# Twenty-one sign tiles of heads 1, 4 and 7 made in the projection stage, kept in DRAM and read back into the sign buffer

### Which function is being tuned?

```python
h = jnp.einsum('ni,hif->hnf', x, W)
s1 = jnp.einsum('hnf,hf->hn', h, a1)
s2 = jnp.einsum('hnf,hf->hn', h, a2)
scores = jax.nn.leaky_relu(s1[:, :, None] + s2[:, None, :], negative_slope=0.2)
scores = jnp.where(adj[None] > 0, scores, -9e15)
att = jax.nn.softmax(scores, axis=-1)
out = jnp.einsum('hnm,hmf->hnf', att, h)          # then heads side by side
return _layernorm(x + jax.nn.elu(out), axis=-1)
```

### What was edited?

Seven groups (g 0 to 6) of each of heads 1, 4 and 7 are "kept" steps, 21 in all. The fourth sign tile of each of these steps is made by ScalarE during the first stage, at column tiles 16 to 25 (14 of them) and 27 to 36 (7). It is put into rows 1 and 2 of the `pos` ring, stored to DRAM (98 KB each), and read into the sign buffer when its step comes. For that, the rows of s1 of the three heads are broadcast into ring rows that are not yet used (3 loads of 384 KB), and s1 is turned and stored three tiles earlier. VectorE waits for the stores before it writes masks 1 and 2 over these places. In a kept step VectorE makes no sign tile, but for g 3 and 6, where it makes one as before; ScalarE makes three, or two in those steps. SyncE's loop of the second stage goes by steps and issues the reads.

```diff
+    KEPT_HEADS, KEPT_GROUPS = (1, 4, 7), 7
+    KEPT = len(KEPT_HEADS) * KEPT_GROUPS
     def dve_tiles(s):
+        if is_kept(s):
+            return 1 if s % GROUPS % 3 == 0 and s % GROUPS else 0
         return 0 if s < RING + SIGNS else 1
...
-            S1_AT = S1_GROUPS * G + 6
-            EARLY_AT, EARLY_EVERY = S1_AT + 12, 4
+            S1_AT = S1_GROUPS * G + 3
+            EARLY_AT, EARLY_EVERY = S1_AT + 15, 4
+            KEPT_AT = 16
...
+            kept_row = (neg[:, 3], pos[:, 3], neg[:, 2])
+            kept_tiles = pos[:, 1:3].rearrange("p r t n -> p (r t) n").bitcast(i8)
+            def kept_tile(k):
+                return KEPT_AT + k * 5 // 7 if k < 14 else EARLY_AT + 1 + (k - 14) * 3 // 2
+            def kept_place(k):
+                return k % (2 * G) if k < 14 else G + k % G
...
                     for m in range(TPC * c - SPILL_LAG, TPC * c - SPILL_LAG + TPC):
                         if SPILL_FROM <= m < SPILL_TO:
                             spill(m)
-                    if c == S1_AT // TPC + 4:
+                    for k in range(KEPT):
+                        if c == (kept_tile(k) + 7) // TPC:
+                            g, i = divmod(k, len(KEPT_HEADS))
+                            sp.wait_ge(kept_made, k + 1)
+                            sp.dma_start(kept_signs[g, i], kept_tiles[:, kept_place(k), :]).then_inc(kept_stored[kept_place(k)], 16)
+                    if c == S1_AT // TPC + 3:
                         sp.wait_ge(s1_copied, 1)
...
+                    if c == S1_AT // TPC + 4:
+                        sp.wait_ge(s1_stored, 16)
+                        for h, row in zip(KEPT_HEADS, kept_row):
+                            sp.dma_start(row.rearrange("p t n -> p (t n)").bitcast(f32), s1_rows[h:h + 1, :].broadcast_to([P, R])) \
+                                .then_inc(kept_row_loaded, 16)
...
+                    if is_kept(s):
+                        h, g = divmod(s, GROUPS)
+                        sp.wait_ge(pos_ready, s - SIGNS + 1)
+                        sp.dma_start(sign[:, s % SIGNS, G - 1, :], kept_signs[g, KEPT_HEADS.index(h)]).then_inc(sign_loaded[s % SIGNS], 16)
...
-                    for t in range(dve_tiles(s), G):
+                    for t in range(dve_tiles(s), G - is_kept(s)):
                         sign_tile(s, t)
...
+                def keep_sign(k):
+                    g, i = divmod(k, len(KEPT_HEADS))
...
+                    act.wait_ge(s2_ready, g + 1)
+                    if kept_before(k):
+                        act.wait_ge(kept_stored[kept_place(k)], 16 * kept_before(k))
+                    nc.scalar.activation(kept_tiles[:, kept_place(k), :], kept_row[i]..., ACT.Sign,
+                                         bias=s2p[:, 0, g * G + G - 1, KEPT_HEADS[i]:KEPT_HEADS[i] + 1]).then_inc(kept_made, 1)
...
                     if s >= RING:
                         dve.wait_ge(masks_used, s - RING + 1)
+                    if 1 <= s <= 2:
+                        dve.wait_ge(kept_made, (14, KEPT)[s - 1])
+                        for i in range((s - 1) * G, s * G):
+                            dve.wait_ge(kept_stored[i], 16 * sum(1 for k in range(KEPT) if kept_place(k) == i))
+                    if is_kept(s):
+                        dve.wait_ge(sign_loaded[s % SIGNS], 16 * kept_loads(s))
```

More of the change, by code:

```diff
@@ L60, in build, with is_kept @@
     FLOOR, TINY, HUGE = 2.0 ** -18, 1.0e-30, 1.0e30
+    KEPT_HEADS, KEPT_GROUPS = (1, 4, 7), 7
+    KEPT = len(KEPT_HEADS) * KEPT_GROUPS
+    def is_kept(s):
+        return s // GROUPS in KEPT_HEADS and s % GROUPS < KEPT_GROUPS
     def dve_tiles(s):
+        if is_kept(s):
+            return 1 if s % GROUPS % 3 == 0 and s % GROUPS else 0
         return 0 if s < RING + SIGNS else 1
@@ L67, in build @@
     weighed_rows = nc.dram_tensor("weighed_rows", [SPILL_TO - SPILL_FROM, P, H * F1], f32, kind="Internal").ap()
+    kept_signs = nc.dram_tensor("kept_signs", [KEPT_GROUPS, len(KEPT_HEADS), P, R], i8, kind="Internal").ap()
     f_s_rows = nc.dram_tensor("f_s_rows", [2 * H, N], f32, kind="Internal").ap()
@@ L188, in build @@
             sign_act, sign_dve = sem("sign_act"), sem("sign_dve")
+            kept_row_loaded, kept_made = sem("kept_row_loaded"), sem("kept_made")
+            kept_stored = [sem(f"kept_stored{i}") for i in range(2 * G)]
+            sign_loaded = [sem(f"sign_loaded{i}") for i in range(SIGNS)]
             pos_ready, masks_ready, masks_used = sem("pos_ready"), sem("masks_ready"), sem("masks_used")
@@ L212, in bytes_made, with kept_before, kept_loads @@
                 return 0 if m < XS else (min(m, 28) - XS + 1) * 27 // 20 + max(m - 28, 0) * 3 // 4
+            kept_row = (neg[:, 3], pos[:, 3], neg[:, 2])
[4 more added lines that the diff above has]
+                return k % (2 * G) if k < 14 else G + k % G
+            def kept_before(k):
+                return sum(1 for n in range(k) if kept_place(n) == kept_place(k))
+            def kept_loads(s):
+                return sum(1 for n in range(s % SIGNS, s + 1, SIGNS) if is_kept(n))
             def early(m):
@@ L303, in _ @@
                             spill(m)
-                    if c == S1_AT // TPC + 4:
+                    for k in range(KEPT):
[4 more added lines that the diff above has]
+                    if c == S1_AT // TPC + 3:
                         sp.wait_ge(s1_copied, 1)
                         sp.dma_start(s1_rows.rearrange("h (j p) -> (h j) p", p=P), s1_t[:]).then_inc(s1_stored, 16)
+                    if c == S1_AT // TPC + 4:
[3 more added lines that the diff above has]
+                                .then_inc(kept_row_loaded, 16)
                     if c == S1_AT // TPC + 6:
-                        sp.wait_ge(s1_stored, 16)
                         load_row(0)
@@ L320, in _ @@
                 load_row(1)
[L321 to L324, removed]
+                for s in range(1, STEPS):
+                    if s % GROUPS == 2 and GROUPS < s < (H - 1) * GROUPS:
+                        load_row(s // GROUPS + 1)
+                    if is_kept(s):
+                        h, g = divmod(s, GROUPS)
+                        sp.wait_ge(pos_ready, s - SIGNS + 1)
+                        sp.dma_start(sign[:, s % SIGNS, G - 1, :], kept_signs[g, KEPT_HEADS.index(h)]).then_inc(sign_loaded[s % SIGNS], 16)
+                    u = (s + 11) // UPS
+                    if s % UPS and SPILL_TO // UT <= u < UNITS and is_spilled(u):
+                        load_unit(u)
+                    if s == 3 * GROUPS + 6:
                         sp.wait_ge(masks_used, 2 * GROUPS)
@@ L327, in _ @@
                             sp.dma_start(z[:, j], x_own[j * P:(j + 1) * P, :].rearrange("p (h f) -> p h f", f=F)).then_inc(own_loaded, 16)
-                    if is_spilled(u):
-                        load_unit(u)
                 for half, tiles in enumerate(ROW_HALVES):
@@ L428, in sign_tile @@
                                                 bias=s2p[:, 0, g * G + t, h:h + 1])
-                    if t == G - 1:
+                    if t == G - 1 - is_kept(s):
                         last.then_inc(sign_act, 1)
+                def keep_sign(k):
+                    g, i = divmod(k, len(KEPT_HEADS))
+                    if k == 0:
+                        act.wait_ge(kept_row_loaded, 16 * len(KEPT_HEADS))
+                    act.wait_ge(s2_ready, g + 1)
+                    if kept_before(k):
+                        act.wait_ge(kept_stored[kept_place(k)], 16 * kept_before(k))
+                    nc.scalar.activation(kept_tiles[:, kept_place(k), :], kept_row[i].rearrange("p t n -> p (t n)").bitcast(f32), ACT.Sign,
+                                         bias=s2p[:, 0, g * G + G - 1, KEPT_HEADS[i]:KEPT_HEADS[i] + 1]).then_inc(kept_made, 1)
                 def high_pos(u):
@@ L476, in _ @@
                         nc.scalar.copy(s1_t[:], psum[0:H * J, S1_BANK, 0:P]).then_inc(s1_copied, 1)
+                    for k in range(KEPT):
+                        if kept_tile(k) == m:
+                            keep_sign(k)
                     s, t = early(m)
```

### Where does the old version spend its time?

One profiled execution on the slowest core, in us unless ns is written; L12 is line 12 of the kernel. 1 busy time (PEld: TensorE's weight loads), 2 busy tenths in 40 slices (PEclk: granted clock), 3 DMA queues, 4 the chain that ended last, 5 costly groups with the idle time before them and its releaser, 6 DMA issues. The chain is left out here.

```text
span 449.9 us, 13421 instructions; the slowest of 8 cores (446.2 to 449.9 us)
## 1 busy us (share of the span) xinstructions
PE 405.7 (90%) x5569; PEld 330.2 (73%) x5569; DVE 415.8 (92%) x716; ACT 346.8 (77%) x513; POOL 26.6 (6%) x33
## 2 busy tenths in 40 slices
PE   3879999999999979999999999999999999999800
PEld 0334444444444579999999999999999999999800
DVE  3789999899997999999999999999999999999890
ACT  4134554668876569999999999999999999999320
POOL 0000000000000000020020020020020020030010
PEclk9989999999999999999999999999999999999965
DMA  7777899988995452311281211211211212000003
GB/s 178 221 234 234 277 297 311 301 275 293 303 311 166 156 118 40 60 27 25 62 166 27 60 27 26 62 25 27 62 26 25 62 25 51 3 1 4 1 5 143
DMA packets 47972, 53.07 MB, mean 118 GB/s; under 512 B 33008, under 2 KB 33056, under 8 KB 47904
## 3 DMA queue, kind: packets, MB, share of 16 engines
q1 hardware_dynamic: 47904, 52.13, 40.4%
HBM read 44.14 MB, written 7.99 MB: 116 GB/s over the span
## 5 line engine op out<-in xcount | busy, mean ns | idle before, releaser
L427 ACT ACTIVATE sign<-s_b,s2p 128x768 int8<-128x768 f32 x294 | 250.5, 929 | 5.3 <-DVE pos L576 5.2
L907 PE MATMUL psum<-ring,pos 128*128 128x130 f16 x2304 | 163.6, 220 | 7.2 <-DVE neg L589 3.8
L907 PE MATMUL psum<-vn,neg 128*128 128x130 f16 x2304 | 162.5, 220 | 0.0
L907 PEld LDWEIGHTS psum<-ring,pos 128*128 128x128 fp8e4 x2304 | 139.7, 97 | 9.5 <-issue 8.7
L861 PE MATMUL psum<-w_hl,ring 128*128 128x512 f16 x576 | 136.0, 388 | 11.2 <-DVE ring L506 9.7
L907 PEld LDWEIGHTS psum<-vn,neg 128*128 128x128 fp8e4 x2304 | 138.8, 98 | 0.0
L861 PEld LDWEIGHTS psum<-w_hl,ring 128*128 128x128 f16 x576 | 53.8, 99 | 73.5 <-ACT ring L389 9.6
L576 DVE SCALAR_TENSOR_TENSOR pos<-sign,near 128x768 uint32<-128x768 uint32 x96 | 91.4, 952 | 0.7 <-ACT sign L427 0.7
L409 ACT ACTIVATE vn<-big 128x520 f16<-128x520 f32 x48 | 31.1, 648 | 40.6 <-DVE big L539 40.5
L557 DVE TENSOR_SCALAR sign<-s_b,s2p 128x768 uint8<-128x768 f32 x90 | 55.7, 619 | 0.0
L589 DVE TENSOR_SCALAR neg<-pos 128x1536 uint32<-128x1536 uint32 x46 | 43.8, 953 | 0.1
(11 more groups left out here) (69 smaller groups left out, 163.9 us busy)
## 6 DMA issues: line engine op xcount, KB each, us to landing
vn<-in_x_c SPq DMA_DIRECT2D x24, 512.0 KB, 6.8
work<-in_adj_t SPq DMA_DIRECT2D x20, 384.0 KB, 6.3
adj_more<-in_adj_t SPq DMA_DIRECT2D x18, 384.0 KB, 6.9
weighed_rows<-big SPq DMA_DIRECT2D x24, 260.0 KB, 6.0
big<-weighed_rows SPq DMA_DIRECT2D x24, 260.0 KB, 3.9
s_b<-in_adj_t SPq DMA_DIRECT2D x10, 384.0 KB, 6.9
s_b<-s_rows SPq DMA_DIRECT2D x8, 384.0 KB, 4.1
vn<-in_x_own SPq DMA_DIRECT2D x6, 256.0 KB, 5.4
```

The costliest lines, as they stand in the source:

```text
L427: last = nc.scalar.activation(sign[:, s % SIGNS, t, :], s1_b[:, h % 2, :], ACT.Sign, bias=s2p[:, 0, g * G + t, h:h + 1])
L907: last = nc.tensor.matmul(acc_of(h, j, side), mask[:, s % RING, t, j * P:(j + 1) * P].bitcast(f8), values, start=first and j == rows[0], s ...
```

### What were the times without the change?

| | before |
|---|---|
| time, median of 3 runs | 453.73 us (453.3 to 454.44) |
| profiled execution, its own time | 453.12 us |
| its span, slowest core | 449.9 us |
| VectorE (DVE) busy | 415.8 us, 92% |
| TensorE matmul (PE) busy | 405.7 us, 90% |
| ScalarE (ACT) busy | 346.8 us, 77% |
| DMA moved | 53.07 MB, mean 118 GB/s |

### Faster or slower?

New time over old: 1.0372, so slower.

The kernel is slower: 471.14 us (470.25 to 472.27) against 454.09 us before, a ratio of 1.0372 with a 95% interval of 1.0333 to 1.0411. The profiled execution took 470.67 us, its slowest core (core 6) spans 468.2 us.

What follows compares the result with a forecast made beforehand. The prediction took VectorE to pace the stretch where masks are made, with TensorE right behind. From 453.7 us it took off 3.5 gained and added 4 for the first stage: 454.2 us, range 449.5 to 459.5.

Steps and rivals of the forecast that it cites:

- 4 us for all of the first stage: First stage: one charge of 4 us for later adjacency tiles and VectorE's wait for the last kept store together.
- The gain: Second stage: taking sign tiles from VectorE and ScalarE's second stage would win back 3.5 us.
- its cap: Second stage: only the 3.8 us that TensorE waits for VectorE's masks, in six waits, can come back.
- The reads of kept signs: Second stage: each 98 KB read has two steps, over 5 us, to land, with DMA at 0.17.
- ScalarE's 19.5 us of new work: First stage: 21 x 0.929 us of tiles fits ScalarE's idle time up to tile 25, tight at tiles 27 to 36.
- The row loads: First stage: 1.15 MB of rows plus 2.06 MB of stores take about 10.5 us at 305 GB/s, delaying some adjacency tiles.
- The wait before mask 2: First stage, tile 38: VectorE stands still 3 to 5 us for the last kept store, some absorbed by idle time.
- The strongest way to slower: First stage: late adjacency tiles and store wait total 8 us or more, unabsorbed, giving 459 us; slower by over 0.3%: 0.41.

### Why was the prediction wrong?

The prediction was 454.2 us, no change; measured were 471.14 against 454.09 us. The main cause is what the first stage was given: with that half left out and the second-stage half kept, the kernel takes 449.43 us, a ratio of 0.9921 against 1.0372 for the whole change. The first-stage half thus costs 4.5%, some 20 us, nearly all of it by two stalls of 10.0 and 8.6 us. I had charged 4 us for all of the first stage. Below, lag is how much later VectorE starts to weigh a column tile than in the kernel before, each on its slowest core.

**The gain was right in size, and its cap was too low.** I said that VectorE's 9.3 us are worth only the 3.8 us in which TensorE waits for masks, and took 3.5 us. The second stage became 4.4 us shorter (272.2 to 267.8 us), and alone the half made the kernel 0.8% faster, 3.6 us. That the second stage gave more than 3.8 us fits the starts of the matmuls, by which the six gaps cost 4.8 us; one is left when this half runs alone. The reads of kept signs were never waited for, as I said.

**That ScalarE's 19.5 us of new work fit into its idle time up to tile 25 was the step that failed first.** I counted the work and not the wait ahead of it. The first kept tile needs three rows of s1 that are issued only when tile 11 is projected and turned, at 57.7 us; ScalarE came for them at 60.2 us and got them at 71.1 us. The splitting of x for the next tiles comes behind that wait in ScalarE's program, so it stood still too, then VectorE, then TensorE. This cost 10.0 us at one tile.

**The row loads were priced at 305 GB/s, together with the stores at about 10.5 us, and I only said that some adjacency tiles would come later.** At that rate the three rows alone (3 x 384 KB, 1.18 MB; I wrote 1.15) are 3.9 us. One row of 3 KB sent to 128 partitions, three times over, went along with 111 to 143 GB/s for about 10 us, with the DMA engines at a share of 0.84 to 1.02. With the same bytes taken from 128 different rows it was 304 to 318 GB/s. So everything behind the loads came late: when ScalarE didn't wait for the rows, VectorE waited 7.9 us for an adjacency tile and the time was still 466.65 us. The page "DMA: Bandwidth & Descriptors" of the Trainium skill says, in its section on queues, rings and completion order, that on each DMA engine descriptors are consumed in ring order; the trace agrees, with an adjacency tile waited for 7.9 us behind loads that no one needed yet. The two, ScalarE's wait and the slow loads, lay over each other, and the slow loads were the larger part. At tile 17 the lag, counted from tile 12, was 8.0 to 9.9 us over the eight cores. When ScalarE made the tiles without waiting for the rows, 6.3 to 8.3 us were left, with rows from 128 different places 2.5 to 6.4 us (one execution), with both 0.6 to 2.5 us (four cores), and without the loads none.

**The wait before mask 2 was the right mechanism with the wrong size.** I saw that SyncE issues the last kept store behind a spill that itself waits for VectorE, and put VectorE's stop at 3 to 5 us, partly absorbed. It was 8.5 us. I let the store be issued about 1.3 us of work before VectorE stops; it was issued at 133.4 us, 0.4 us after. From there to mask 2 it took 8.1 us and not the 6.0 us of a spill's landing. With the last seven stores left out the stop is gone and the kernel takes 461.59 us, 8.1 us less by the ratios. Nothing was absorbed: the lag was 22.4 us at tile 34 and 22.9 us at tile 47, of which 1.2 us is there from the start.

**A small piece is seen but not isolated.** Between tiles 17 and 24 the lag grows by some 3 us on the slowest core, also without the row loads; on two of the eight cores it doesn't grow. ScalarE waits there 2.3 us for s2 and 2.4 us for an earlier store to free its place. I have no run that takes these two away alone, so that they are the cause is not shown.

The strongest way to slower that I named, late adjacency tiles and the store wait adding up to 8 us or more, went the right way, but ended at 459 us. It put late tiles and store wait together at 8 us, which is about what the store wait took alone; the stall at the row loads, 10.0 us, came on top.

### What carries over to other kernels?

Work given to an engine with idle time brings its waits along: before counting busy time, ask when its first input lands and what that engine has to do next for others. In a stretch where the DMA share is at 1.0, look at the rate and not only at the share. To load a row for all partitions earlier, or outside of that stretch, is what this suggests; no run here tries it. When a buffer is handed back by a store, follow the issuing queue from the last thing it waits for to the landing; here that was a spill that waited for the very engine that then waited for the store.

### What was unexpected of the hardware?

While three loads that each send one row of 3 KB to 128 partitions were under way, the DMA engines moved 109 to 143 GB/s at a share of 0.84 to 1.09. With loads of the same size and piece from 128 rows in the same place they moved 304 to 318 GB/s. In the quiet second stage such a load is not slow to land (a median of 3.7 us for 384 KB, 7 loads), and while one was under way 192 GB/s were moved at a share of 0.67 (a stretch and its busy times of PE, PEld, DVE, ACT and POOL, then clock, DMA share, GB/s):

```profile
236.40:238.50 2.10, 2.10 (x41) 2.10 (x39) 2.10 (x4) 2.10 (x4) 0.00 (x0) 1.00 0.67 192
```

Three in a row are not needed for the slow rate. In the run whose three loads came from 128 different rows only the row of head 0 is still sent to all partitions in the first stage, issued at 76.0 us among loads of x and adjacency:

```profile
79.00:81.00 2.00, 2.00 (x18) 1.05 (x17) 2.00 (x4) 1.50 (x4) 0.00 (x0) 1.00 0.97 115
```

That is not so each time: while the same load was under way in the kernel before, from 76.0 to 84.3 us, no 2 us moved less than 243 GB/s. What makes the difference stays open.
